# Counting 144 head tiles in 14 short batches instead of 112 in nine of 15 slots

## The edit

The head has 144 tiles, the last 16 with windows of five nodes, and 14 batches, seven of 10 slots and seven of 11: five to build counts, four or five to sum, one for the product, and five slots to add. Gathered slots are 160 a layer. Stages 16 to 19 come a round later than before, the pair of the head comes at stage 20, and the last four stages are three slots apart. The accumulator's zeroing is in three parts a stage, ScalarE's copy of the table rows comes a tick earlier, and two buffers share another's memory.

```diff
--- before.py
+++ after.py
@@ -63,17 +63,16 @@
-HEAD_BODIES = 7
+HEAD_BODIES = 9
 HEAD_TILES = HEAD_BODIES * BODY_TILES
-PHASES = ((4, 8, 2, 96), (3, 12, 4, 48), (2, 16, 3, 0))
-BATCH_SLOTS = 15
-BUILD_SLOTS = 8
-SUM_SLOTS = 6
-ADD_SLOTS = 8
+PHASES = ((5, 6, 1, 138), (5, 5, 2, 128), (4, 8, 4, 96), (3, 12, 4, 48), (2, 16, 3, 0))
+LENGTHS = (10,) * 7 + (11,) * 7
+ADD_SLOTS = 5
 LAST_ADD_SLOTS = 4
...
 P_HEAD = 256
-SWAP = 16
+GAP = 16
+SWAP = 20
@@ -83,8 +82,9 @@
 LAST_BLOCKS = NODE_STS - LAST * PAIR
-ZERO_COLS = -(-PAIRS * PAIR_COLS // (LAST - SWAP - 1))
-ZEROS = STAGES + LAST - SWAP - 1
+ZERO_PARTS = 3
+ZERO_COLS = -(-PAIRS * PAIR_COLS // ((LAST - SWAP - 1) * ZERO_PARTS))
+ZEROS = STAGES + (LAST - SWAP - 1) * ZERO_PARTS
 OUT_STEPS = N // PAIR_COLS
@@ -106,12 +106,48 @@
         for turn in range(turns):
-            yield m, m * BATCH_SLOTS, width, batch, tile + turn * batch, done
+            yield m, sum(LENGTHS[:m]), width, batch, tile + turn * batch, done
             m, done = m + 1, done + batch
 BATCHES = sum(turns for _, _, turns, _ in PHASES)
-assert BATCHES * BATCH_SLOTS + LAST_ADD_SLOTS <= (FIRST_STAGE + SWAP) * BODY
+def build_slots(m):
+    return LENGTHS[m] // 2
+def sum_slots(m):
+    return LENGTHS[m] - build_slots(m) - 1
+def stage_slot(q):
+    if q < GAP:
+        return (FIRST_STAGE + q) * BODY + 1
+    if q < SWAP:
+        return (FIRST_STAGE + q + 1) * BODY + 1
+    return (FIRST_STAGE + LAST) * BODY + 1 - 3 * (LAST - q)
+def ready_round(q):
+    return FIRST_STAGE + q + (1 if GAP <= q < SWAP else 0)
+def tables_ahead(q):
+    return sum(stage_slot(k) + 8 <= stage_slot(q) + 1 for k in range(STAGES))
+def updates_ahead(q):
+    return sum(k <= q or stage_slot(k) + 1 < stage_slot(q) + 8 for k in range(STAGES))
+assert len(LENGTHS) == BATCHES and sum(LENGTHS) + LAST_ADD_SLOTS <= stage_slot(SWAP)
 assert FIRST_STAGE + LAST == ROUNDS
@@ -174,7 +210,7 @@
         TB = sb("TB", [P, 2, PAIR, F])
-        TB_LAST = sb("TB_LAST", [P, LAST_BLOCKS, F])
+        TB_LAST = HOT_KEY[:, :, :].rearrange("p k c -> p (k c)")[:, 0:LAST_BLOCKS * F].rearrange("p (c f) -> p c f", f=F)
@@ -208,7 +244,8 @@
         OH = sb("OH", [P, 2, ST_TILES, WINDOW])
-        GS = sb("GS", [P, 2, ST_TILES, F])
+        GS = HOT_KEY[:, :, :].rearrange("p k c -> p (k c)")[:, 0:2 * ST_TILES * F].rearrange(
+            "p (s v f) -> p s v f", s=2, v=ST_TILES)
@@ -415,9 +452,9 @@
                 for q in range(STAGES):
-                    tick = slot - ((FIRST_STAGE + q) * BODY + 1)
+                    tick = slot - stage_slot(q)
                     if 0 <= tick < ticks:
-                        stages(tick, q, pair_of(q), FIRST_STAGE + q, PAIR if q < LAST else LAST_BLOCKS,
+                        stages(tick, q, pair_of(q), ready_round(q), PAIR if q < LAST else LAST_BLOCKS,
                                SWAP < q < LAST)
@@ -586,7 +623,7 @@
             nc.gpsimd.memset(BD[:, :, :], 0.0).then_inc(s_bdz, 1)
-            swapped = LAG + SWAP
+            swapped = LAG + GAP
             nc.gpsimd.iota(LEASTI[:, 0:swapped * BODY_TILES], [[1, swapped], [0, BODY_TILES]], base=2 - LAG,
@@ -927,12 +964,12 @@
                     scale_and_shift(1, q, b * PAIR, blocks)
+                if late and tick in (3, 5, 7) and ready < GEN_BODIES:
+                    at = ((q - (SWAP + 1)) * ZERO_PARTS + (tick - 3) // 2) * ZERO_COLS
+                    nc.vector.memset(ACC[:, 0, at:at + ZERO_COLS], 0.0).then_inc(s_zero, 1)
                 if tick == 6 and ready < GEN_BODIES:
...
                     nc.vector.memset(ACC[:, 1, b * PAIR_COLS:end], 0.0).then_inc(s_zero, 1)
-                    if late:
-                        nc.vector.memset(ACC[:, 0, ds((q - (SWAP + 1)) * ZERO_COLS, ZERO_COLS)], 0.0
-                                         ).then_inc(s_zero, 1)
                 if tick == 9:
@@ -966,13 +1003,13 @@
                     for m, start, width, batch, tile, done in batches():
-                        k = slot - start - BATCH_SLOTS
+                        k = slot - start - LENGTHS[m]
                         slots = ADD_SLOTS if m + 1 < BATCHES else LAST_ADD_SLOTS
...
                         k = slot - start
-                        if 0 <= k < BUILD_SLOTS:
-                            for a in share(k, BUILD_SLOTS, batch):
+                        if 0 <= k < build_slots(m):
+                            for a in share(k, build_slots(m), batch):
                                 head_onehots(done + a, tile + a, width)
@@ -1165,7 +1202,7 @@
                     nc.scalar.activation(H[:, 0:wide], PS[:, B_TR, 0:wide], ACT.Copy).then_inc(ht_ready[2], 1)
-                if tick == 9:
+                if tick == 8:
                     if blocks == PAIR:
@@ -1218,15 +1255,15 @@
                         k = slot - start
-                        if 0 <= k < BUILD_SLOTS:
+                        if 0 <= k < build_slots(m):
                             if k == 0:
                                 act.wait_ge(h_sum[n], m + 1)
-                            for a in share(k, BUILD_SLOTS, batch):
+                            for a in share(k, build_slots(m), batch):
                                 for half in range(2):
...
                                                          PS[:, B_PIECE[half], 0:cols], ACT.Copy).then_inc(h_ev[n], 1)
-                        if k == BUILD_SLOTS + SUM_SLOTS:
+                        if k == LENGTHS[m] - 1:
                             act.wait_ge(h_sum[n], m + 2)
@@ -1335,7 +1372,7 @@
-                    pe.wait_ge(t_ev[2], max(q, 1) if apart else q + 1)
+                    pe.wait_ge(t_ev[2], tables_ahead(q) + 1 if apart else q + 1)
                     settle(pe)
@@ -1351,7 +1388,7 @@
-                    pe.wait_ge(x_ev, min(q + 3, STAGES + 1) if apart else q + 2)
+                    pe.wait_ge(x_ev, updates_ahead(q) + 1 if apart else q + 2)
                     for c in range(blocks):
@@ -1406,12 +1443,12 @@
                         k = slot - start
-                        if 0 <= k < BUILD_SLOTS:
-                            for a in share(k, BUILD_SLOTS, batch):
+                        if 0 <= k < build_slots(m):
+                            for a in share(k, build_slots(m), batch):
                                 count_edges(done + a, HI * R * width // 2)
-                        elif BUILD_SLOTS <= k < BUILD_SLOTS + SUM_SLOTS:
-                            sum_rows(k - BUILD_SLOTS, batch, R * width, done)
-                        elif k == BUILD_SLOTS + SUM_SLOTS:
+                        elif build_slots(m) <= k < LENGTHS[m] - 1:
+                            sum_rows(k - build_slots(m), sum_slots(m), batch, R * width, done)
+                        elif k == LENGTHS[m] - 1:
                             head_product(m, batch, width)
@@ -1422,18 +1459,18 @@
-                def sum_rows(k, batch, group, done):
+                def sum_rows(k, slots, batch, group, done):
                     slab = ARENA[:, 0:batch * HI * group].rearrange("p (a c) -> p a c", a=batch)
...
                             pe.wait_ge(h_add[n], done)
-                    for hi in share(k, SUM_SLOTS, HI):
+                    for hi in share(k, slots, HI):
                         rows = X[:, hi, :] if n == 0 else ACC[:, 0, hi * P:(hi + 1) * P]
...
                                                 start=hi == 0, stop=hi == HI - 1)
-                    if k == SUM_SLOTS - 1:
+                    if k == slots - 1:
                         last.then_inc(h_sum[n], 1)
```

## What the kernel has to compute

```python
def conv(x, src, dst, edge_type, ew, W, root, bias):      # a relation layer
    xj = x[src]                                           # E = 100000, x: [6250, 128]
    m = sum((edge_type == r)[:, None] * (xj @ W[r]) for r in range(4)) * ew[:, None]
    return segment_sum(m, dst, 6250) + x @ root + bias

h = relu(layernorm(x))
x = x + conv(relu(conv(h, ..., W1, root1, b1)), ..., W2, root2, b2)
h = relu(layernorm(x))
x = x + third_layer(h, src, dst, edge_attr_4, edge_attr_10)   # gathers y = h @ W_l1 by src
```

## Baseline

| | us |
|---|---|
| time before, median of 3 runs | 2793.94 (2791.95 to 2794.23) |
| profiled execution, its own time | 2787.45 |
| its span | 2785.6 |
| PE busy | 2248.1 (81%) |
| POOL busy | 2028.8 (73%) |
| DVE busy | 1662.6 (60%) |
| ACT busy | 924.6 (33%) |
| idle before the gathers of the relation layers | 449.0, of it issue 402.2 |

### One profiled run, no edit

The page is one execution under the profiler, slowest core; times in us unless marked ns, Lnnn a source line. Parts: engine busy times, 40 slices in busy tenths (PEclk is TensorE's granted clock), DMA queues, the critical chain, the costliest instruction groups (busy, mean ns, idle before and its releaser), DMA issues.

```text
span 2785.6 us, 49903 instructions
## 1 busy us (share of the span) xinstructions
PE 2248.1 (81%) x13973; PEld 1836.2 (66%) x13973; DVE 1662.6 (60%) x5874; ACT 924.6 (33%) x2613; POOL 2028.8 (73%) x2148
## 2 busy tenths in 40 slices
PE   2888778888767677888888866798888888999997
PEld 1667666777755566666777756576666666677676
DVE  6445555555433445444566655477777777777776
ACT  4222222222211222222333322244444444444443
POOL 2677777777777677777777777577777777777775
PEclk9999999999977899999999988699999999999998
DMA  8211111222232111111222222221111212112113
GB/s 222 65 53 53 53 54 55 60 60 60 59 109 59 49 53 53 53 54 53 58 59 61 59 61 58 50 57 57 56 57 57 57 56 57 57 57 57 56 57 86
DMA packets 111154, 174.49 MB, mean 63 GB/s; under 512 B 38666, under 2 KB 72280, under 8 KB 110922
## 3 DMA queue, kind: packets, MB, share of 16 engines
q0 software_dynamic: 69008, 143.28, 18.3%
q1 hardware_dynamic: 41994, 29.34, 3.7%
HBM read 159.43 MB, written 17.13 MB: 63 GB/s over the span
## 4 chain that ended last, share of the span: by engine, by line
POOL 40%; issue 30%; PE 13%; DMA 9%; DVE 5%; ACT 3%; DVEq 1%; POOLq 1%; ACTq 0%
POOL GT L649 39%; DMA GT<-table_h,STAGE 6%; PE PS L1509 5%; DMA GT<-table_y,STAGE 2%; PE PS L1393 2%; PE PS L1421 2%; PE PS L1475 1%; PE PS L1480 1%; PE PS L1375 1%; DVE OH L961 1%; ACT SS L1208 1%; DVE ACC L899 1%; ACT ARENA L1227 1%; DVE ARENA L1048 0%; DVE HOT_KEY L982 0%
## 5 line engine op out<-in xcount | busy, mean ns | idle before, releaser
L649 POOL DMA_INDIRECT GT<-table_h,STAGE x1344 | 1280.1, 952 | 449.0 <-issue 402.2
L649 POOL DMA_INDIRECT GT<-table_y,STAGE x784 | 739.7, 943 | 261.5 <-issue 228.6
L1393 PE MATMUL PS<-OH,GT 128*128 128x128 f32 x2688 | 566.8, 313 | 302.7 <-DMA GT<-table_h,STAGE 276.4
L1393 PEld LDWEIGHTS PS<-OH,GT 128*128 128x128 f32 x2688 | 420.7, 202 | 428.0 <-DMA GT<-table_h,STAGE 342.0
L899 DVE TENSOR_TENSOR ACC<-ACC,PS 128x32 f32 x1360 | 256.1, 188 | 587.7 <-PE PS L1375 423.6
L1208 ACT ACTIVATE SS<-PS 128x512 f32<-128x512 f32 x336 | 200.7, 597 | 1187.4 <-PE PS L1393 1187.4
L1509 PE MATMUL PS<-OH,ARENA 128*128 128x128 f32 x3136 | 443.8, 301 | 104.0 <-DVE ARENA L1051 104.0
L1509 PEld LDWEIGHTS PS<-OH,ARENA 128*128 128x128 f32 x3136 | 409.7, 211 | 131.6 <-DVE ARENA L1051 130.9
L1271 ACT ACTIVATE GS<-GT,V 128x128 f32<-128x128 f32 x784 | 299.0, 397 | 316.3 <-DMA GT<-table_y,STAGE 315.4
L1375 PE MATMUL PS<-SS,WREL 128*128 128x128 f32 x2704 | 391.5, 292 | 12.6 <-DVE ACC L899 8.4
L961 DVE TENSOR_SCALAR OH<-IOTA,V 128x128 f32<-128x128 f32 x1344 | 377.6, 360 | 26.0 <-PE PS L1393 21.5
(11 more groups left out here) (141 smaller groups left out, 1898.4 us busy)
## 6 DMA issues: line engine op xcount, KB each, us to landing
GT<-table_h,STAGE POOLq DMA_INDIRECT x1344, 2.5
GT<-table_y,STAGE POOLq DMA_INDIRECT x784, 2.5
basis_t<-in_basis SPq DMA_DIRECT2D x1, 4000.0 KB
ARENA<-basis_t SPq DMA_DIRECT2D x200, 20.0 KB
table_h<-ACC SPq DMA_DIRECT2D x23, 128.0 KB
table_y<-TB SPq DMA_DIRECT2D x23, 128.0 KB, 1.8
out_x<-X SPq DMA_DIRECT2D x1, 2944.0 KB
X<-in_x SPq DMA_DIRECT2D x3, 768.0 KB, 12.1
```

The lines of the kernel that those rows point to most:

```text
L649: pool.indirect_dma_start(out=GT[:, s * ST_TILES + j, :], out_offset=None, in_=table, in_offset=IDX(ap=STAGE[:, s, j:j + 1], axis=0)).then ...
L1393: last = nc.tensor.matmul(PS[:, B_OUT + s % 2, j * P:(j + 1) * P], rows, OH[:, s % 2, j, :], start=True, stop=True)
```

## A guess before measuring

The prediction took GpSimd's gathers, one every 1.25 us, to pace the two relation layers. From 2794 us it took 80 for removed slots and added 20 for stalls: 2734 us, range 2715 to 2775.

## Timing with the edit

Run time went down by 1.1%.

| | before | after |
|---|---|---|
| time, median of 4 runs, us | 2792.94 (2789.23 to 2794.23) | 2761.49 (2758.65 to 2762.53) |
| ratio to before, 95% interval | | 0.989 (0.9878 to 0.9903) |
| profiled execution's own time, us | 2787.45 | 2762.53 |
| its span, us | 2785.6 | 2760.7 |

The kernel is 31 us faster by the medians, where 80 us of gather slots were taken out. It lies inside the range of the prediction, 27 us above its value.

A forecast was written before the change was run, and what follows sets the result against it.

The forecast's parts named there:

- taking 8 slots out of each is worth 80 us: Two relation layers: 32 more tiles counted instead of gathered, 8 x 4 x 1.25 x 2 = 80 us less if gathers set the pace.
- the 0.25 us of the sum: Body of each slot: eight TensorE matmuls taken at 0.25 us each back to back, 2.0 us a slot.
- The rival: Gather matmuls really need 0.42 us, TensorE paces everywhere, some 60 us more per layer, ending near 2910 us; slower given 0.10.
- I take back 20 us for stalls in order between TensorE, ScalarE and VectorE: Relation layers: 20 us added back to the forecast time for engines waiting on one another in order.
- neither engine is near full: Relation layers: copies and one-hots grow too, but ScalarE and VectorE have room; no separate time was added.
- at its limit in seven batches: Second layer, three-node batches: TensorE needs 56 us against 55, by a way of adding that leans high.
- The last stage keeps its distance from the last slot: Ends of the layers: last stage stays as far from the last slot as before; no time added.

## Looking back

### Why the prediction was right in direction and its gain nearly twice too large

**What was forecast and held.** The forecast was 60 us less, 2734 us with a range of 2715 to 2775; measured were 31 us less, 2761.5 us. The two relation layers are paced by GpSimd's gathers, one every 1.25 us, and taking 8 slots out of each is worth 80 us while that pace holds. Four fifths of it came in the first layer, which is 32.3 us shorter of the 39.8 taken out. It also held that TensorE's matmuls on gathered rows only seemed to need 0.42 us: they went to 0.35 us, though not to the 0.25 us of the sum, and TensorE was busy 94 us more in 25 us less span. The rival, that these matmuls need their 0.42 us, fill TensorE and make the kernel slower, near 2910 us, did not come.

**The step that was too small.** "I take back 20 us for stalls in order between TensorE, ScalarE and VectorE", with "neither engine is near full" for ScalarE's copies and VectorE's one-hots. The 20 us were not worked out from any row. By the two profiled executions 55 us came back (49 by the medians), so that the time fell within the range is owed to the range's width and not to this term. The largest part is VectorE's one-hots (the 0-1 matrices from which TensorE counts edges), which the sum priced at nothing. With all of them narrowed to 16 columns, and TensorE's instructions unchanged, the kernel ran in 2725.1 us instead of 2761.5, and the second layer in 806.6 us instead of 832.0. That takes away also what the one-hots of the kernel before cost; the share of the change is from the traces of before and after. They cost time in two ways:

- *Longer gathers.* A gather beside a one-hot of the head took 72 ns more than the median of 944 ns on average, 31 ns more in the kernel before. In the change the 1280 gathers are busy 27 us above their median length; before, 1344 gathers were 11 us above it. That is 16 us on the path that sets the pace, 6.6 in the first layer and 9.5 in the second, nearly all that the first layer fell short of, and 14 of the 16 us lie in gathers beside such a one-hot. With 16-column one-hots the gathers averaged 948 ns instead of 965. The Trainium skill (SBUF — State Buffer, Who interferes with whom) names a port pair shared by VectorE and GpSimd, which a `tensor_scalar` in a two-port mode holds for the whole instruction. The trace agrees in that the gathers beside wide `tensor_scalar` one-hots are the longer ones. The same section infers that a `tensor_tensor` with two inputs in SBUF leaves GpSimd's descriptor writing free and holds up only GpSimd's reads. Here the gathers averaged 959 ns with one-hots made by `tensor_tensor` over half the columns, so the measurement goes against that inference.
- *Waits in the second layer.* GpSimd's waits there rose from 2.8 to 21.0 us, nearly all in the last four batches of the head. TensorE waited for one-hots in the stretches where counts are built, busy 19 of 25 us, then was full where rows are summed, 24 of 25, where it could not catch up. With one-hots 0.22 us a pair shorter the waits fell to 9.9 us, and with 16 columns to 8.1 us. So 13 of the 18 us go with the one-hots, and 5 remain.

**TensorE "at its limit in seven batches".** Half right. The forecast was that TensorE's work would just exceed the time of the seven longer batches in the second layer. It is full in the summing stretches, but its whole work fits: the same instructions at nearly the same clock ran in 806.6 us, where 804 is the full gain. Cutting its counting matmuls to 16 columns was meant to show this directly and did not, since the granted clock fell from 0.98 to 0.84 in the layer and the kernel slowed to 2776.5 us.

**"The last stage keeps its distance from the last slot".** True of the slots, and the sum put nothing for the waits between the layers. Two waits grew by 7.5 us each, 15 us in all. The 3 MB reload of the node rows is tied to a stage that now comes in the last slots: it was issued at 870.8 us (809.9 in the kernel before), 5.5 us ahead of the layer's last gather, which took 8.3 us to land and be used. Issued two stages earlier it left 3.8 us for that and gave back 4.7 us of the wait, and the kernel took 2754.8 us. Ahead of the third layer, narrowing the zeroing to one column a memset made the wait 1.9 us shorter (28.5 us), but kernels that keep it waited 28.0 to 30.6 us, so its part is not settled. In each of the two waits TensorE's eight product instructions took 2.06 us instead of 1.14 to 1.17, at a granted clock of 0.62 and 0.50 instead of 1.00 and 0.97. The rest is put down to the closer last stages by the chain of waits alone.

**What stays open.** Why shorter one-hots shorten the second layer's waits so much, yet spreading them over six slots instead of five, with four left for the sums, changed nothing (ratio 0.9882 against 0.989). Either crowding in the slot is not the reason, or the fuller summing slots took back what it gave. The hand-over of each tile from VectorE to TensorE to ScalarE is a candidate, and no run isolated it. Open too is why a gather beside a one-hot lost 72 ns here and 31 ns in the kernel before.

The main cause of the measured outcome: 80 us of gather slots are gone, and some 34 us of it were given back in the layers, by longer gathers (16 us) and by waits of the second layer (18 us), and 15 us between the layers, of which a misplaced reload is 5. VectorE's added one-hot work is the largest single part, some 27 us: 14 of the 16 us, which lie in gathers beside a one-hot, and 13 of the 18, since with 16-column one-hots these waits fell from 21.0 to 8.1 us (and the gathers from 965 to 948 ns). The other 5 us of the waits and some 10 us between the layers have no cause that a run shows.

### What to carry to other kernels

Where one engine sets the pace, price added work on the other engines also by what it does to the pacing engine's own instructions: compare their mean with their median in stretches with and without that work. Adding the busy shares of the others does not show it. And where stages are moved, list every transfer and memset that hangs on a stage number and see where each lands: those near a layer's last slot are paid in full.

### What the runs showed of the hardware

- GpSimd's indirect gathers, 944 ns by the median, averaged 965 ns in the kernel with 288 pairs of wide one-hots on VectorE, 959 with `tensor_tensor` of half the columns, 948 with 16 columns, and 952 in the kernel before with 224 wide pairs. The excess over the median was 0.10 us per microsecond of one-hot for both operations, but 0.06 in the kernel before.
- A `tensor_scalar` over 16 columns with two per-partition scalars still took 305 ns, against 486 ns for 392 columns: cutting the width to 4% saved little more than a third.
- TensorE's granted clock was 0.84 instead of 0.98 in the second layer when about an eighth of its instructions (576 of 4854) got 16 columns instead of 196 to 490, though it was busy 719 of 842 us, the same share as before the edit (at the lower clock the same matmuls are busy longer). The kernel with less TensorE work was 15 us slower.
